# A fused attention and feed-forward kernel: another order for its first heads, its step closings and its last pass

### Which function is being tuned?

```python
x = x + xattn(ctx, ctx, layernorm(x), ssm_kernel, D, 8)      # x, ctx: (8, 256, 512) f32
x = x + ffn(layernorm(x), w_gate_up, w_down)
# xattn: 32 heads of 8 rows; pairs kv[i, j] = k[i] * v[j], each convolved causally along
#        the 512 positions with the head's kernel, plus D * kv; then summed over i with q[i]
# ffn:   gate_up = h @ w_gate_up.T (2 x 2048); silu(gate) * up; @ w_down.T
```

### Which lines change?

It changes the order of work and the queues. `x` of the first step is loaded from two queues, batch by batch, and the first Toeplitz block in two halves. The first head's pairs and the second step's statistics are moved ahead on VectorE. A head's four row blocks (heads 0 to 9) have a bank each, two of them the down projection's. The warm-up products are fewer and use a zeroed tile. The transposes of a closing step (`h`) in the first eight passes stand behind the second up product instead of ahead of it. The last pass runs its down products chunk by chunk over four banks, and the last two steps are stored from two queues. The weight loads come after the third head's Toeplitz load.

```diff
+        def y_bank(g, j):
+            return (Y_BANK, Y_BANK + 1, D_BANK, D_BANK + 1)[j]
+        def d_bank(p, i):
+            return D_BANK + (i % 2 if p < len(PASSES) - 1 else i - blocks_to[p])
+        def multiply_pairs(eng, g):      # the two products of pair_products, on either engine
...
+        def closing_behind(s):
+            return closing(s) if s - LAG < GROUPS else None
+        def closing_ahead(s):
+            return closing(s) if s - LAG >= GROUPS else None
...
     # SyncE
             sp.dma_start(kpad[:, 0:KROW], kp[:, 0:KROW]).then_inc(kpad_written, 16)
+            for b in range(BLOCK_BATCHES - 1):
+                load_first_x(1, b)
             sp.wait_ge(kpad_written, 16)
-            load_toep(0)
-            for bb in range(BB):
-                for b in range(BLOCK_BATCHES):
-                    sp.dma_start(batch_of(acc_of(0, bb), b), batch_rows(x, 0, bb, b)).then_inc(x_loaded[bb], 16)
+            sp.dma_start(toep[0][:, 2 * P:L], toeplitz(0, 2 * P, 2 * P)).then_inc(toep_near, 16)
+            load_first_x(1, BLOCK_BATCHES - 1)
+            sp.dma_start(toep[0][:, 0:2 * P], toeplitz(0, 0, 2 * P)).then_inc(toep_loaded[0], 16)
             load_toep(1)
+            load_x(1)
...
-                if s == 0:
-                    for i in range(WNAT):
-                        load_natural(i)
...
                     load_toep(s + 2)
+                if s == 0:
+                    for i in range(WNAT):
+                        load_natural(i)
...
+            for n in (STEPS - 2, STEPS - 1):
+                sp.wait_ge(added, blocks_to[-1] - BB * (STEPS - 1 - n) - 1)
+                for b in range(BLOCK_BATCHES):
+                    sp.dma_start(batch_rows(out, n, 0, b), batch_of(acc_of(n, 0), b)).then_inc(stored, 16)
     # GpSimd
+                if g == 1:
+                    pool.wait_ge(q_normed, BB)
...
-            pair_products(0)
     # ScalarE
+            for b in range(BLOCK_BATCHES):
+                act.dma_start(batch_of(acc_of(0, 0), b), batch_rows(x, 0, 0, b)).then_inc(x_loaded[0], 16)
...
-                if closing(s) is not None:
-                    round_h(closing(s))
+                if closing_ahead(s) is not None:
+                    round_h(closing_ahead(s))
                 if p is not None:
                     round_a(p, 1)
+                if closing_behind(s) is not None:
+                    round_h(closing_behind(s))
+            for n in (STEPS - 2, STEPS - 1):
+                act.wait_ge(added, blocks_to[-1] - BB * (STEPS - 1 - n))
+                for b in range(BLOCK_BATCHES):
+                    act.dma_start(batch_rows(out, n, 1, b), batch_of(acc_of(n, 1), b)).then_inc(stored, 16)
     # VectorE (split_h of a closing likewise behind multiply(p, 1))
+            nc.vector.memset(oT[:, 0:P], 0.0).then_inc(nothing, 1)
...
+            dve.wait_ge(c_evac, BB)
+            multiply_pairs(nc.vector, 0)
             query_deviation(0)
             normalise_query(0)
+            dve.wait_ge(q_normed, BB)
+            query_deviation(1)
     # TensorE (transpose_h of a closing likewise behind gate_up(p, 1, 1))
+                    if n == 0 and bb > 0:
+                        warm(2)
...
-                wait(pe, y_evac, y_at[g] + j - 1)
+                wait(pe, y_evac, y_at[g] + j + 1 - LB)
...
-                    nc.tensor.transpose(ps[:, GATE_BANK, 0:P], ident[:, :], ident[:, :])
+                    nc.tensor.matmul(ps[:, GATE_BANK, 0:P], oT[:, 0:P], oT[:, 0:P], start=True, stop=True)
+            def down_last(p):
+                w, i = PASSES[p][0], blocks_to[p]
+                pe.wait_ge(d_loaded[w % 2], 32 * ((w - GROUPS) // 2 + 1))
+                pe.wait_ge(y_evac, y_at[H])
+                for c in range(CHUNKS):
+                    pe.wait_ge(a_split, CHUNKS * p + c + 1)
+                    for q in range(BB * TILE_STEPS):
+                        if c == 0 and q < 2:
+                            pe.wait_ge(added, i + q - 1)
+                        for n, (a, b) in enumerate(PARTS):
+                            ins = nc.tensor.matmul(
+                                ps[:, d_bank(p, i + q), :], a_part[p % 2][a][:, c * TILE + q * P:c * TILE + (q + 1) * P],
+                                w_d[w % 2][b][:, c * 512:(c + 1) * 512],
+                                start=c == 0 and n == 0, stop=c == CHUNKS - 1 and n == 2)
+                        if c == CHUNKS - 1:
+                            ins.then_inc(d_ready, 1)
+            pe.wait_ge(nothing, 1)
+            warm(8)
             pe.wait_ge(ident_ready, 4)
-            warm(10)
             transpose_c(0)
-            warm(28)
+            warm(5)
```

More of the change, by code:

```diff
@@ L141, in xattn_ffn @@
         x_loaded = [sem(f"x_loaded{i}") for i in range(BB)]
+        toep_near = sem("toep_near")
+        nothing = sem("nothing")
         toep_loaded = [sem(f"toep_loaded{i}") for i in range(2)]
@@ L223, in block_at @@
             return {0: 0, 2: 1}.get(place)
+        def y_bank(g, j):
[3 more added lines that the diff above has]
+        def multiply_pairs(eng, g):
+            c = head_view(cT, g % STEP_HEADS, CW)
+            o = kv[g % 2][:, :].rearrange("p (a w) -> p a w", w=PAIRS)
+            od = o[:, :, 0:DIAG * HD].rearrange("p a (d i) -> p a d i", i=HD)
+            step_a = STEP_HEADS * CW
+            eng.tensor_tensor(od, _pattern(c, [(step_a, JB), (0, DIAG), (1, HD)]),
+                              _pattern(c, [(step_a, JB), (1, DIAG), (1, HD)]), ALU.mult)
+            eng.tensor_tensor(o[:, :, DIAG * HD:PAIRS], c[:, :, 0:DIAG], c[:, :, DIAG:2 * DIAG],
+                              ALU.mult).then_inc(kv_ready, 1)
         def head_of(s):
@@ L260, in averaged @@
             n = s // STEP_HEADS + 1
-            return n if n < STEPS and s % STEP_HEADS == (1 if n < ACC_STEPS else 2) else None
+            return n if 1 < n < STEPS and s % STEP_HEADS == (1 if n < ACC_STEPS else 2) else None
         def few(g):
@@ L349, in load_rows @@
                         sp.dma_start(batch_of(cnat[:, bb, :], b), batch_rows(ctx, n, bb, b)).then_inc(c_loaded[bb], 16)
-                if n < ACC_STEPS:
+                if 1 < n < ACC_STEPS:
                     load_x(n)
@@ L411, in store_step, with load_first_x @@
                         sp.dma_start(batch_rows(out, n, bb, b), batch_of(acc_of(n, bb), b)).then_inc(stored, 16)
+            def load_first_x(bb, b):
+                sp.dma_start(batch_of(acc_of(0, bb), b), batch_rows(x, 0, bb, b)).then_inc(x_loaded[bb], 16)
             for bb in range(BB):
@@ L449, in _ @@
                 for n in range(STEPS):
-                    second = n % TILE_STEPS if end[n] < len(PASSES) - 1 else 0
-                    if end[n] == p - 1 - second:
+                    second = n % TILE_STEPS
+                    if end[n] == p - 1 - second and end[n] < len(PASSES) - 1:
                         store_step(n)
@@ L476, in pair_products @@
                     pool.wait_ge(c_evac, (n + 1) * BB)
[L477 to L484, removed]
+                multiply_pairs(nc.gpsimd, g)
             def differences(g):
@@ L532, in evac_y @@
                 if few(g):
-                    bank, done = (0, 0, 1, 0)[j], (1, 3, 5, 6)[j]
+                    bank, done = Y_BANK + (0, 0, 1, 0)[j], (1, 3, 5, 6)[j]
                 else:
-                    bank, done = j % 2, j + 1
+                    bank, done = y_bank(g, j), j + 1
                 act.wait_ge(y_ready, y_at[g] + done)
@@ L538, in evac_y @@
                     wait(act, multiplied, 3 * (g - 1))
-                y = ps[:, Y_BANK + bank, 0:B * PAIRS].rearrange("p (b w) -> p b w", w=PAIRS)
+                y = ps[:, bank, 0:B * PAIRS].rearrange("p (b w) -> p b w", w=PAIRS)
                 o = ysb[g % 2][:, :].rearrange("p (j b w) -> p j b w", b=B, w=YW)[:, j, :, :]
@@ L784, in add_down @@
                 to = acc_of(PASSES[p][1][q // BB], q % BB)
-                nc.vector.tensor_tensor(to, ps[:, D_BANK + i % 2, :], to, ALU.add).then_inc(added, 1)
+                nc.vector.tensor_tensor(to, ps[:, d_bank(p, i), :], to, ALU.add).then_inc(added, 1)
+            nc.vector.memset(oT[:, 0:P], 0.0).then_inc(nothing, 1)
             dve.wait_ge(kp_loaded, 32)
@@ L835, in _ @@
                     split_w(*e)
-                if closing(s) is not None:
-                    split_h(closing(s))
+                if closing_ahead(s) is not None:
+                    split_h(closing_ahead(s))
                 if p is not None:
                     multiply(p, 1)
+                if closing_behind(s) is not None:
+                    split_h(closing_behind(s))
                 if multiplied_in(s) is not None:
@@ L892, in convolve @@
             def convolve(g, j):
+                if j == 0 and g == 0:
+                    pe.wait_ge(toep_near, 16)
+                elif j == 0 or j == 2 and g == 0:
+                    pe.wait_ge(toep_loaded[g % 2], toep_count(g))
                 if j == 0:
```

(20 more changed lines are left out.)

### Where does the old version spend its time?

How to read it: one execution, slowest core, us unless ns; L and a number is a source line. 1 busy time by engine, 2 the same in 40 slices (tenths; PEclk the granted TensorE clock), 3 DMA queues, 4 the chain that set the end, 5 groups by cost and what they waited for, 6 DMA issues and landing times.

```text
span 745.4 us, 9223 instructions
## 1 busy us (share of the span) xinstructions
PE 722.3 (97%) x3342; PEld 590.0 (79%) x3342; DVE 409.1 (55%) x517; ACT 242.6 (33%) x687; POOL 237.3 (32%) x198
## 2 busy tenths in 40 slices
PE   8996999999999999999999999999999999999996
PEld 7674788878888878888888888888888888888884
DVE  3879687675675644747455564756544532222222
ACT  3555544444344332333233232332332111111110
POOL 3424243422442424442344233532441111211210
PEclk9999999999999999999999999999999999999999
DMA  4342676675756956754555555645544455455522
GB/s 148 107 128 68 204 276 224 199 262 209 247 183 208 307 206 225 231 181 135 192 193 187 205 194 156 230 137 170 194 180 169 170 198 197 173 213 219 224 76 56
DMA packets 55053, 139.43 MB, mean 187 GB/s; under 512 B 7552, under 2 KB 27008, under 8 KB 46816
## 3 DMA queue, kind: packets, MB, share of 16 engines
q1 hardware_dynamic: 50304, 113.60, 45.4%
q10 hardware_dynamic: 4704, 25.23, 8.8%
HBM read 109.25 MB, written 29.56 MB: 186 GB/s over the span
## 4 chain that ended last, share of the span: by engine, by line
PE 87%; DVE 4%; issue 3%; SPq 2%; ACT 2%; DMA 1%; POOL 1%; POOLq 0%; DVEq 0%; ACTq 0%
PE ps L960 46%; PE ps L981 22%; PE ps L911 11%; PE ps L863 5%; PE ps L899 3%; DMA toep<-kpad 1%; DVE oT L712 1%; DVE xn L741 1%; DVE prod L690 0%; DVE prod L694 0%; SPq L422 0%; SPq L359 0%; SPq L349 0%; SPq L415 0%; DVE acc L785 0%
## 5 line engine op out<-in xcount | busy, mean ns | idle before, releaser
L960 PE MATMUL ps<-hT_hi,gu_hi 128*128 128x512 f32 x512 | 213.3, 417 | 0.0
L504 POOL TENSOR_TENSOR a_lo<-a_full,a_hi 128x512 fp32r<-128x512 f32 x64 | 82.8, 1293 | 373.8 <-ACT a_hi L602 373.8
L960 PE MATMUL ps<-hT_hi,gu_lo 128*128 128x512 f32 x512 | 200.5, 392 | 0.0
L960 PE MATMUL ps<-hT_lo,gu_hi 128*128 128x512 f32 x512 | 199.8, 390 | 0.0
L785 DVE TENSOR_TENSOR acc<-ps,acc 128x512 f32<-128x512 f32 x128 | 88.0, 688 | 102.9 <-PE ps L981 102.9
L776 DVE TENSOR_TENSOR a_full<-ps,a_full 128x512 f32<-128x512 f32 x64 | 44.2, 691 | 164.3 <-PE ps L960 164.3
L960 PEld LDWEIGHTS ps<-hT_hi,gu_lo 128*128 128x128 f32 x512 | 96.1, 188 | 20.8
L960 PEld LDWEIGHTS ps<-hT_lo,gu_hi 128*128 128x128 f32 x512 | 96.3, 188 | 20.4
L960 PEld LDWEIGHTS ps<-hT_hi,gu_hi 128*128 128x128 f32 x512 | 96.2, 188 | 20.4 <-DVE hT_lo L763 0.2
L981 PE MATMUL ps<-d_hi,a_hi 128*128 128x512 f32 x256 | 105.1, 411 | 1.4 <-POOL a_lo L504 1.4
L543 ACT ACTIVATE ysb<-ps 128x256 f32<-128x256 f32 x128 | 49.8, 389 | 158.0 <-PE ps L911 126.3
(11 more groups left out here) (61 smaller groups left out, 754.6 us busy)
## 6 DMA issues: line engine op xcount, KB each, us to landing
gu_hi<-gu_parts SPq DMA_DIRECT2D x24, 1024.0 KB, 6.5
gu_lo<-gu_parts SPq DMA_DIRECT2D x24, 1024.0 KB, 8.9
d_hi<-d_parts SPq DMA_DIRECT2D x24, 512.0 KB, 3.5
d_lo<-d_parts SPq DMA_DIRECT2D x24, 512.0 KB, 4.5
wnat<-in_L_ffn_w_gate_up SPq DMA_DIRECT2D x32, 256.0 KB, 3.4
gu_parts<-gu_hi ACTq DMA_DIRECT2D x8, 1024.0 KB, 3.9
gu_parts<-gu_lo ACTq DMA_DIRECT2D x8, 1024.0 KB, 6.8
toep<-kpad SPq DMA_DIRECT2D x22, 192.0 KB, 2.9
```

Source lines behind the costliest of these rows:

```text
L504: nc.gpsimd.tensor_tensor(lo, a_full[:, c, 0:columns(p)], hi.bitcast(F32), ALU.subtract).then_inc(a_split, 1)
L960: ins = nc.tensor.matmul(ps[:, UP_BANK if up else GATE_BANK, 0:columns(p)], w_gu[w % 2][a][:, at:at + P], hT_cols(b, steps[0], 0, columns( ...
```

### What were the times without the change?

| | before |
|---|---|
| median of 3 runs | 746.96 us (746.92 to 747.98) |
| profiled execution, its own time / span | 747.16 us / 745.4 us |
| TensorE busy | 722.3 us (97%) |
| VectorE busy | 409.1 us (55%) |
| TensorE busy, 12 to 20 us | 6.82 of 8 us |
| TensorE busy, 20 to 50 us | 27.57 of 30 us (VectorE 26.23) |
| TensorE busy, 50 to 75 us | 18.70 of 25 us (VectorE 23.27) |
| TensorE busy, 130 to 715 us | 582.11 of 585 us |
| TensorE busy, 715 us to the end | 23.16 us |

### What did the forecast say?

TensorE was taken as the limit in the passes, unchanged in amount, with gains only around them: 747.0 - 3 - 1.8 - 3 = 739.2 us. The prediction was 739.0 us, range 735.8 to 742.4.

### Did it help?

Run time went down by 1.3%.

The changed kernel takes 736.86 us (median of 4 runs, 736.51 to 739.07) against 747.39 us for the kernel before; the ratio is 0.9865, with a 95% interval of 0.9844 to 0.9886.

A forecast was written before the change was run, and what follows sets the result against it.

The forecast's parts named there:

- the lead-in: Ten heads of attention before the feed-forward passes: earlier queries and fewer waits, counted as a 3 us gain.
- the closings: Two ends of a step in the passes: TensorE's 2.9 us of waits for down-weight splits get covered, counted as 1.8 us.
- the tail: After the last pass: a 1.43 us TensorE wait filled and stores issued from two queues, counted as 3 us.
- head 0 near 9.5 us: Start of attention: pairs on VectorE, half a Toeplitz block and fewer warm-ups let the first head start near 9.5 us.
- the first products near 17 us: VectorE's first attention products: expected near 17 us instead of 19.94, as the queries are ready about 3 us earlier.
- the lead would then hold: Later heads: each costs 5.20 us of TensorE and about 4.9 us of VectorE, so the time gained early is kept.
- four banks take away short waits: Attention heads' row blocks: more banks remove short waits for evictions; no separate size was given.
- The move of the second statistics: Attention heads on VectorE: 1.27 us of statistics for two blocks leave its busy stretch.
- The charge of 1 us for a cold TensorE: First head: it may run at the lower clock with less warm-up, so about 1 us was set against the gains.
- The give-back for the late hidden transposes: Ends of a step: the second of two hidden transposes comes late for the next pass, reckoned at 1.1 us.
- the gain of the second queue: Final stores: sixteen take 7.41 us to issue from one queue; with two the last is issued about 3 us sooner.
- the filled wait: Last pass: TensorE's 1.43 us wait for the last split is filled by the chunk order, within the 3 us gain.

### Why the prediction held in sum, and which of its terms were mis-sized

The forecast was 739.0 us from gains of 3 us in the lead-in, 1.8 us at the closings and 3 us in the tail (these add up to 739.2 us; the other 0.2 us had no term). The kernel took 736.86 us. Sign and range held; the lead-in was sized at about half. By the traces the lead-in gave 2.7 us more than forecast, the closings about 1.0 us more and the tail 0.8 us less, so the total came out closer than its terms in part by luck, as one miss went the other way.

**The main cause** is that the heads of attention that run ahead of the feed-forward passes are a chain between TensorE, ScalarE, VectorE and GpSimd, and the change shortened it twice. The first gate-up product comes 5.69 us earlier (78.57 against 84.26 us), more than half of the 10.7 us by which the span shrank. The two parts are:

- The opening brought the first products on VectorE from 19.94 to 16.84 us. With only the four banks undone the first products stayed at 16.81 us and the lead-in was still 3.12 us shorter than before the change. More than half of the 3.10 us is the normalisation of the first queries, which no longer runs beside GpSimd's pairs. With GpSimd's wait alone taken out it needed 2.70 us instead of 1.00 us, the first products and the first gate-up product both came 1.84 us later, and the kernel took 738.30 us. The Trainium skill's page "SBUF — State Buffer", section "Who interferes with whom", says that a VectorE instruction in a mode with two ports, which a `tensor_scalar` can enter, shares a pair of ports with GpSimd, and that whichever of the two issues first holds the pair for its whole instruction while the other is blocked. The trace agrees: GpSimd's product began first (12.39 against 12.46 us), and 2.70 us is the 1.00 us plus most of that product's 1.90 us. The mode itself is not in the trace.
- Four banks instead of two for a head's row blocks took away TensorE's waits for evictions. With the banks alone undone the kernel took 739.36 us: 2.5 us more, with 2.2 us of waits for evictions back and the first gate-up product at 81.14 us, 2.57 us later. About 2.1 us of that are the banks'; 0.46 us arose at the seventh head, whose convolution ran at a lower granted clock in that execution (6.04 us instead of 5.02 us).

**Lead-in, step by step.** The forecast had head 0 near 9.5 us, the queries near 13 us and the first products near 17 us; the trace has 9.98, 13.15 and 16.84. That the lead would then hold was right too: 1.84 us of delay at the first products were 1.84 us at the first gate-up product. Three sizes were wrong. The step "four banks take away short waits" put no number on them, and they were about 2.1 us. The move of the second statistics out of VectorE's busy stretch was counted on, and with it alone undone the kernel took 736.95 us, 0.1 us more: VectorE was busy there but not the limit, since it then waited 1.33 us for the next head's evictions anyway. The charge of 1 us for a cold TensorE did not come due. Its granted clock was 1.00 over head 0, whose first 12 records took 3.18 us, in line with 5.02 us for 20 of a later head. (In other executions the clock fell later in the lead-in, which the forecast did not have; the last section shows it.)

**Closings.** The mechanism was right. The two waits of TensorE for the split of a down-weight (2.9 us) are gone. The give-back for the late hidden transposes was reckoned at 1.1 us and is one wait of 0.5 us. With the closings alone undone three executions took 739.45 to 739.70 us, 2.8 us more (a fourth, of 1949.26 us, is left aside), and between the first gate-up product and the last pass the two traces differ by 2.85 us; the term was 1.8 us. Of the 2.85 us the waits explain 2.4 us; the remaining 0.46 us stand in TensorE's busy time over that stretch (644.89 us before, 644.43 us after), and their cause stays open.

**Tail.** The term of 3 us was too large: the tail went from 13.36 to 11.2 us. The forecast noted that the gain of the second queue contains that of the filled wait, but missed that the chunk order works against the stores. That order, which takes each half of the down products through all four blocks in turn, completes no block until all four are half done, so the first store begins 4.94 us after the last earlier product instead of 4.23 us. With all stores from one queue and the chunk order kept, the kernel took 739.91 us and the tail 14.02 us, longer than before the change. The filled wait of 1.43 us is therefore worth nothing without the second queue, and the second queue shortens the tail by 2.82 us with it. The second queue with the old order of the down products was not tried, so it stays open whether the chunk order is worth having at all.

The parts undone one by one do not add up to the gain: the opening 4.6 us, the banks 2.5, the closings 2.8 and the second queue 3.05 make 12.95 us, against 10.5 us. Three things in the record go that way, and they were not weighed against each other. The chunk order's own loss is 0.66 us. The kernel before took 747.67 and 747.88 us beside the single parts, against 747.39 us beside the changed kernel, which is up to 0.5 us for each part. And in the traces with a part undone TensorE's granted clock fell where it stayed at 1.00 in the changed kernel's: at the seventh head that cost 0.46 us with the banks undone, 0.46 us with the opening undone and about 0.5 us with the second queue undone. With the opening undone another 1.38 us stand at the low clock ahead of the first products, and 0.69 us is a later landing of `x`. How much of this belongs to the order of the work and how much to those executions was not tried; the opening's own worth is better read from the first products, 3.10 us.

### What carries over to other kernels?

In a chain of engines, follow one item (here a head) to the moment at which the next engine takes it up: a delay at the first such moment was carried some 60 us without loss, while work taken from an engine with a busy share of nearly 90% (26.23 of 30 us) was worth 0.1 us, as that engine then waited. When a short operation on VectorE sets that moment, look at what GpSimd does beside it, and let it wait. Before a part is priced by a trace, compare a stretch that its edit leaves alone: here the granted clock at the seventh head was worth 0.46 us in a trace read for the banks. When a tail is bounded by the issuing of stores, first ask when the first block is complete: an order that keeps TensorE busier can complete it later.

### What did the runs show of the hardware that was not expected?

TensorE's granted clock fell in some executions and not in others behind nearly the same waits. The changed kernel and the one with a single store queue have the same program up to the tail. In both, ahead of the seventh head's convolution, TensorE waited 1.74 us, worked for 1.2 us and waited another 1.5 us. In the first the clock stayed at 1.00 and the convolution took 5.02 us; in the second the clock was 0.50, the 1.2 GHz level, from 54 to 58 us and the convolution took 6.91 us. The first gate-up product came 0.5 us later in the second. Three more traces have a low clock there (two banks 6.04 us, the old opening 6.11 us, the second statistics late 6.62 us), and two have none (the kernel before, 5.10 us, and GpSimd without its wait, 5.02 us).

A longer wait goes the same way. With the old opening and four banks, TensorE had one record in 14.0 to 16.5 us, and its granted clock in the next 1.8 us was 0.50, and 0.80 on average in the 3.7 us after that; its next eight transposes took 1.97 us, against 1.04 us in the changed kernel. In the kernel before, with 0.02 us of TensorE's work from 15.0 to 15.9 us, the clock stayed at 1.00.

The normalisation of the first queries is two instructions on VectorE, 0.54 us each in the changed kernel. Beside GpSimd's product of 1.90 us, which began just before them (0.08 us), the first took 2.10 us and ended 0.28 us behind that product; the second took 0.67 us. These are the kernel before's; without GpSimd's wait they differ by at most 0.01 us.

Issuing a store of 64 KB takes 0.46 us of its queue (7.39 us for sixteen, 3.61 us for eight), and a second engine's queue issues beside it at the same rate (3.68 us for eight).
